# Decoder layer on one core: 18 instead of 22 units of maxima in front, relative scores among the scored units, reordered first key tile

## What was changed

The front has 18 units; of the 20 groups of relative scores 11 (0 to 10) stay in it and 9 go behind the scores of turns 0, 1, 3, 4, 5, 7, 8, 9 and 11. The second key half is divided ahead of the table, and written to memory ahead of the first keys' stacks on the sync queue. The first shift placement goes ahead of the loads of the gate weights, the relative values and w3. The preparation of gate and hidden weights, the turning of values 1, the first tile's projections and the last turning move by a few places. The arithmetic is the same.

```diff
--- before.py
+++ after.py
@@ -85,7 +85,7 @@
 
 LAG = 2
 POTH = LAG + 1
-AHEAD = 22
+AHEAD = 18
 HH = H // 2
 REL_GROUPS = 10
 
@@ -100,15 +100,11 @@
     [("fold", 0)],
     [("kT", 0)],
     [("kT", 1)],
-    [("rel", 10), ("rel", 11)],
     [("xv", 0)],
     [("xv", 1)],
-    [("rel", 12), ("rel", 13)],
-    [("rel", 14), ("rel", 15)],
-    [("rel", 16), ("rel", 17)],
-    [("rel", 18), ("rel", 19)]]
-
-REL_BEHIND = {}
+    [("rel", 10)]]
+
+REL_BEHIND = {0: 11, 1: 12, 3: 13, 4: 14, 5: 15, 7: 16, 8: 17, 9: 18, 11: 19}
 
 
 PAIRS = [step for steps in STEPS_BEHIND for step in steps if step[0] in ("rel", "fold") or step[1] == 0]
@@ -122,7 +118,7 @@
 
 
 
-TURN_BANK = (7, 2, 2, 2, 2, 2, 2, 7)
+TURN_BANK = (7, 7, 2, 2, 2, 2, 2, 7)
 
 EARLY_SHIFTS = (AHEAD - 1) // G
 
@@ -421,8 +417,8 @@
             write_queries(0)
             write_keys(0)
             stack_queries(sp, 0, 0)
+            write_keys(1)
             stack_keys(sp, 0, 0, 0)
-            write_keys(1)
             stack_keys(sp, 0, 1, 0)
             stack_two(sp, 0, 2, 0)
             stack_queries(sp, 1, 0)
@@ -434,10 +430,6 @@
                              (rows[:], vectors.partition_broadcast(P))):
                 sp.dma_start(dst, src).then_inc(ld_cross, 16)
             stack_second_queries()
-            sp.dma_start(g_whole[:, W1:W2], w1).then_inc(ld_gates, 16)
-            sp.dma_start(g_whole[:, W2:], w2).then_inc(ld_gates, 16)
-            sp.dma_start(slide[:], relv).then_inc(ld_slide, 16)
-            sp.dma_start(w3_sb[:], w3.rearrange("(k p) o -> p k o", p=P)).then_inc(ld_w3, 16)
 
             def place_shift(f, half):
                 sp.wait_ge(negm_cut, 4 * f + 2 * half + 2)
@@ -451,9 +443,15 @@
                                  m_way[f, half, ip].rearrange("m (e h) t -> (m e) h t", e=2)
                                  ).then_inc(shift_placed[f][half], 16)
 
-            for f in range(2):
-                for half in range(2):
-                    place_shift(f, half)
+
+            place_shift(0, 0)
+            sp.dma_start(g_whole[:, W1:W2], w1).then_inc(ld_gates, 16)
+            sp.dma_start(g_whole[:, W2:], w2).then_inc(ld_gates, 16)
+            sp.dma_start(slide[:], relv).then_inc(ld_slide, 16)
+            sp.dma_start(w3_sb[:], w3.rearrange("(k p) o -> p k o", p=P)).then_inc(ld_w3, 16)
+            place_shift(0, 1)
+            for half in range(2):
+                place_shift(1, half)
 
             sp.wait_ge(relv_ready, 2)
             for f in range(2):
@@ -830,16 +828,16 @@
                 if u % G == 0 and u >= G:
                     turn_shift(u // G - 1)
             for q in range(UNITS):
+                if q == 31:
+                    turn_probabilities(0, 1)
+                scores(q)
                 if q == 25:
                     attention_out(0)
                 if q == 28:
                     cross_q(0)
-                if q == 31:
-                    turn_probabilities(0, 1)
-                scores(q)
                 if q + AHEAD == UNITS:
                     turn_shift(2 * B - 1)
-                if q in (6,):
+                if q in (6, 10):
                     turn_values(q // G - 1)
                 if q + AHEAD < UNITS:
                     natural(q + AHEAD)
@@ -847,8 +845,8 @@
                     values(q - LAG)
                 if q in REL_BEHIND:
                     relative(REL_BEHIND[q])
-                if q in (11, 14, 18, 22, 26):
-                    turn_values(1 if q == 11 else q // G - 1)
+                if q in (14, 18, 22, 26):
+                    turn_values(q // G - 1)
                 if q in PE_RV:
                     relative_values(0, PE_RV.index(q))
                 if q == 24:
@@ -863,8 +861,8 @@
             cross_values(0)
             values(UNITS - 2)
             values(UNITS - 1)
+            relative_values(1, 1)
             turn_values(2 * B - 1)
-            relative_values(1, 1)
             relative_values(1, 0, (0, 1))
             turn_x(1, 0)
             relative_values(1, 0, (2, 3))
@@ -1083,8 +1081,6 @@
                         copy_cross_values()
                 if u % G == 0 and u >= G:
                     copy_shift(u // G - 1)
-                if u == 18:
-                    copy_gate_weights()
             for q in range(UNITS):
                 if (q + AHEAD) % G == 0 and q + AHEAD <= UNITS:
                     copy_shift((q + AHEAD) // G - 1)
@@ -1097,7 +1093,6 @@
                 if q == 27:
                     copy_q(0)
                 if q == 29:
-                    copy_hidden_weights(0, 0)
                     cross_exp(0, 0)
                     cross_exp(0, 1)
                     copy_probabilities(0, 0)
@@ -1106,8 +1101,12 @@
                 probabilities(q)
                 if q in REL_BEHIND:
                     copy_relative(REL_BEHIND[q])
+                if q == 10:
+                    copy_gate_weights()
                 if q in PE_RV:
                     copy_relative_values(0, PE_RV.index(q))
+                if q == 28:
+                    copy_hidden_weights(0, 0)
                 if q == 30:
                     copy_hidden_weights(0, 1)
             copy_values(2 * B - 1)
@@ -1267,21 +1266,20 @@
                 gp.tensor_tensor(h_part[layer][1][:, c], h_whole[layer][:, c], h_part[layer][0][:, c],
                                  ALU.subtract).then_inc(h_cut[layer], 1)
 
-            for n in range(B):
+            for n in range(EARLY_SHIFTS - 1):
                 cut_shift(n)
-            lower_gate_weights(0)
-            lower_gate_weights(1)
             for q in range(FLAT):
                 flatten(q)
-            for n in range(B, EARLY_SHIFTS):
-                cut_shift(n)
+            cut_shift(EARLY_SHIFTS - 1)
             for q in range(UNITS):
                 if (q + AHEAD) % G == 0 and q + AHEAD <= UNITS:
                     cut_shift((q + AHEAD) // G - 1)
                 keep_border(q)
                 if q + 3 < UNITS:
                     flatten(q + 3)
-                if q == 2:
+                if q in (11, 12):
+                    lower_gate_weights(q - 11)
+                if q == 8:
                     centre_slide()
                 if q == 19:
                     first_residual(0)
@@ -1357,9 +1355,9 @@
 
             cut_projection(0)
             cut_projection(1)
+            cut_projection(2)
             dve.wait_ge(ld_table, 16 * N_TABLE)
             cut_table()
-            cut_projection(2)
             dve.wait_ge(far_ready, 1)
             for f in range(2):
                 last = v.tensor_scalar(far_add[:, B * f:B * f + B, :],
@@ -1546,8 +1544,8 @@
                     add_biases()
             for q in range(UNITS):
                 add_relative(q)
-                if q in (6, 12):
-                    keep_values(q // G - (1 if q == 6 else 2))
+                if q in (6, 10):
+                    keep_values(q // G - 1)
                 if q in (15, 19, 23, 27):
                     keep_values(q // G - 1)
                 if q + AHEAD < UNITS:
@@ -1571,16 +1569,17 @@
                 if q == 28:
                     mask_scores(0, 0)
                     mask_scores(0, 1)
+                if q == 29:
+                    lower_hidden_weights(0, 0)
             keep_values(6)
-            lower_hidden_weights(0, 0)
-            lower_hidden_weights(0, 1)
             moments(1, 0, 0)
             moments(1, 0, 1)
             normed(1, 0, 0)
             normed(1, 0, 1)
+            lower_hidden_weights(0, 1)
+            cut_x(0)
             keep_values(2 * B - 1)
             sum_reciprocal(1)
-            cut_x(0)
             turn_relative(1, 0)
             turn_relative(1, 1)
             gated(0, 0)
```

## The program it belongs to

```python
# x, context: (4, 256, 128) float32; 16 heads of 8 columns
# 1. self attention, as attn_* and the two relative tables (65 x 8) are used:
rel = clip(j - i, -32, 32) + 32
score[b,h,i,j] = (q[b,h,i] . k[b,h,j] + q[b,h,i] . rel_k_emb[rel]) / sqrt(8)
p = softmax(score)
o[b,h,i] = sum_j p * (v[b,h,j] + rel_v_emb[rel])
x1 = layernorm(x + o @ Wo + b_o)
# 2. cross attention over context, one head of 128, with a mask
x2 = layernorm(x1 + softmax(mask(q k / sqrt(128))) v @ Wo + bo)
# 3. ternary network: silu gate (128 -> 512), two gelu layers (512 x 512), out
x3 = layernorm(x2 + w3(gelu(h2(gelu(h1(silu(w1 x2) * w2 x2))))))
```

## Where the time went without the edit

| what | value |
|---|---|
| measured, median of 3 runs (lowest to highest) | 227.04 us (226.97 to 227.65) |
| the profiled execution | 226.39 us, span 224.6 us |
| TensorE matmul busy | 195.4 us, 87% |
| VectorE / ScalarE / GpSimd busy | 156.6 / 124.8 / 103.5 us |
| mean granted TensorE clock | 0.96 of full |
| stretch 41 to 60 us: TensorE, VectorE, ScalarE busy | 17.07, 16.91, 14.04 us of 19.00 |
| stretch 76.5 to 87 us: the same | 7.73, 10.43, 5.42 us of 10.50 |
| stretch 87 to 104 us: the same | 16.57, 7.78, 11.43 us of 17.00 |
| `relative` copies to R (L978), ScalarE | 16 of 1030 ns each |

### Its profile

One profiled execution on the slowest core, in us unless ns is written; L12 is line 12 of the kernel. 1 busy time (PEld: TensorE's weight loads), 2 busy tenths in 40 slices (PEclk: granted clock), 3 DMA queues, 4 the chain that ended last, 5 costly groups with the idle time before them and its releaser, 6 DMA issues.

```text
span 224.6 us, 4815 instructions
## 1 busy us (share of the span) xinstructions
PE 195.4 (87%) x1882; PEld 143.5 (64%) x1882; DVE 156.6 (70%) x351; ACT 124.8 (56%) x198; POOL 103.5 (46%) x156
## 2 busy tenths in 40 slices
PE   7985599998859797999878868999999999999990
PEld 4643357677737464766655646577877888787890
DVE  6798799999698997653988658679583264672024
ACT  4800048749944545785754796496734955654220
POOL 9207354147959484853798715280673030030003
PEclk9996589999997997999999999999999999999999
DMA  5376999910000000002250006020000000010001
GB/s 162 106 206 182 224 294 283 308 50 11 10 1 12 9 3 3 13 12 75 115 187 3 1 3 187 3 93 3 0 0 0 0 4 0 0 47 0 3 0 47
DMA packets 14438, 14.93 MB, mean 66 GB/s; under 512 B 1872, under 2 KB 11344, under 8 KB 14416
## 3 DMA queue, kind: packets, MB, share of 16 engines
q1 hardware_dynamic: 12928, 12.92, 19.6%
q10 hardware_dynamic: 1488, 1.71, 3.2%
HBM read 12.33 MB, written 2.29 MB: 65 GB/s over the span
## 4 chain that ended last, share of the span: by engine, by line
PE 44%; DVE 20%; ACT 10%; SPq 9%; POOL 9%; DMA 4%; issue 3%; POOLq 0%; DVEq 0%; ACTq 0%
PE ps L788 17%; PE ps L691 5%; DVE mq L1379 5%; PE ps L773 5%; PE ps L649 4%; SPq L382 3%; PE ps L629 3%; DMA m_way<-mt 3%; DVE R L1410 3%; ACT R L978 2%; POOL flat L1220 2%; PE ps L733 2%; PE ps L812 2%; PE ps L755 2%; SPq L417 2%
## 5 line engine op out<-in xcount | busy, mean ns | idle before, releaser
L1379 DVE TENSOR_REDUCE mq<-ps 128x2 f32<-128x512 f32 x64 | 41.0, 682 | 4.5 <-PE ps L608 4.3
L788 PE MATMUL ps<-hid,h_upper 128*128 128x512 f32 x128 | 41.0, 402 | 1.1 <-issue 0.5
L608 PE MATMUL ps<-k_st,q_st 128*128 128x256 bf16 x128 | 24.3, 303 | 8.0 <-DMA k_st<-k_way 4.7
L788 PEld LDWEIGHTS ps<-hid,h_upper 128*128 128x128 f32 x128 | 23.4, 188 | 7.3 <-DVE hid L1540 1.0
L788 PE MATMUL ps<-hid,h_lower 128*128 128x512 f32 x64 | 25.0, 390 | 0.0
L994 ACT ACTIVATE poth<-ps 128x512 f32<-128x512 f32 x32 | 19.0, 593 | 10.6 <-DVE ps L1407 10.4
L1235 POOL TENSOR_SCALAR rstd<-mv 128x2 f32<-128x2 f32 x12 | 3.1, 262 | 45.9 <-DVE mv L1483 45.6
L629 PE MATMUL ps<-flat,k_st 128*128 128x128 bf16 x256 | 20.5, 225 | 2.8 <-ACT poth L994 2.2
L1220 POOL COPY flat<-q_st 128x512 bf16<-128x512 bf16 x32 | 22.1, 694 | 0.0
L1410 DVE TENSOR_TENSOR R<-ps,R 128x512 f32<-128x512 f32 x32 | 21.8, 682 | 0.3
L608 PEld LDWEIGHTS ps<-k_st,q_st 128*128 128x128 bf16 x128 | 11.9, 119 | 15.8 <-DVE mq L1379 8.4
(11 more groups left out here) (152 smaller groups left out, 419.8 us busy)
## 6 DMA issues: line engine op xcount, KB each, us to landing
h_whole<-in_h SPq DMA_DIRECT2D x2, 1024.0 KB, 5.1
k_st<-k_way SPq DMA_DIRECT2D x12, 128.0 KB, 4.4
q_way<-q_part SPq DMA_DIRECT2D x4, 192.0 KB, 3.9
k_way<-k_part SPq DMA_DIRECT2D x4, 192.0 KB, 2.9
k_st<-k_way ACTq DMA_DIRECT2D x6, 128.0 KB, 4.6
q_st<-q_way SPq DMA_DIRECT2D x6, 128.0 KB, 4.4
slide<-in_relv SPq DMA_DIRECT2D x1, 768.0 KB, 6.8
xT_sb<-in_xT SPq DMA_DIRECT2D x2, 256.0 KB, 3.1
```

What stands on the lines that cost most here:

```text
L608: last = mm(ps[:, n % 2, e * S:(e + 1) * S], positions(f, b, h), keys(b, h), start=True, stop=True)
L788: last = mm(ps[:, BANKS[f][o], :], h_part[layer][m][:, c:c + P], hid[f][:, layer, a, k, :], start=(k == 0 and n == 0), stop=(k == NO - 1 a ...
L1379: v.tensor_reduce(mq[:, at, h:h + 2], ps[:, n % 2, :].rearrange("p (h j) -> p h j", h=2), AX.X, ALU.max).then_inc(nat_read, 1)
```

## Timing with the edit

New time over old: 0.9745, so faster.

The changed kernel takes 221.17 us (median of 4 runs, 220.99 to 222.14) against 227.01 us before (4 runs, 226.97 to 227.65): 0.9745 of the time, 95% interval 0.9711 to 0.9778, 5.84 us less. The profiled execution took 220.99 us with a span of 219.2 us, 5.4 us less than the span before.

The account below looks back on a forecast made before the run. VectorE was taken to set the pace until the last maxima near 86.6 us, then TensorE. The terms gave 227.0 - 3.7 - 1.3 = 222.0 us; the forecast was 222.2 us, range 219.0 to 225.5.

Parts of the forecast that it names:

- the largest term: Scores around the last maxima: four more units finished before VectorE's last maxima end, 4.5 us net, of which 3.7 us counted.
- VectorE paces the stretch, and four units move into it: Up to the last maxima VectorE sets 2.33 us turns while TensorE waits; four more units' scores, 6.7 us, are then behind.
- The last maxima come 2.2 us later: End of VectorE's maxima, near 86.6 us: 3.2 us of additions, less 1.7 us of idle, plus 0.7 us for a turning.
- one more turning of shifts: Among the scored units: a further turning of shifts falls there and costs an estimated 0.7 us.
- slow clock to move on to later units: TensorE after the last maxima: part of the 4.5 us is slow clock that should meet units 14 and 15; 3.7 kept.
- The net gain of the stretch: Scores up to and behind the last maxima: 6.7 us less 2.2 us leaves 4.5 us, of which 3.7 us kept.
- The reorderings give 1.3 us: Later TensorE work: score matmuls or other work put into waits could give 2.1 us; 1.3 us counted.
- three waits like the 0.71 us before the last turning of values: TensorE waits late in the kernel, to be filled with scores or other work: together 2.1 us possible, 1.3 us counted.
- The keys divided ahead give nothing: Front, keys divided before the table: no gain; first stack issued about 0.9 us later, absorbed by a later DMA wait.
- the start of the additions at 51.5 us: End of the front: with 18 units there, unit 0's additions can begin about 51.5 us instead of 60.59.
- The strongest way to the other side: Nine ScalarE copies of relative scores, 1.03 us each, stretch nine turns from 2.33 to 3.0 us: 6.0 us lost, about 228.0.

## Looking back

### Why the prediction came out right, and which steps of it did not

The prediction was 222.2 us, 219.0 to 225.5, faster with a chance of 0.84; 221.17 us were measured, against 227.01 before. The mechanism of the largest term was right. That the sum came so close is partly luck, as its two gains missed in opposite ways: 3.7 us were expected from the units and 5.0 came, 1.3 us from the reorderings and 0.44 came. The main cause of the gain is this. Maxima on VectorE pace the kernel until about 86.4 us, before and after the change: with 22 units in front the last maxima end at 86.35 us, with 18 at 86.40. But after the change four more units of scores have been computed by then, so that the next scores on TensorE are those of unit 15 at 88.70 us, which came at 95.31 us before, 6.61 us later. With 22 units put back in front, and the rest of the change kept, the kernel took 226.37 us, 0.9956 of the time before, where the whole change has 0.9745. A better TensorE clock is a small part of it: at a mean granted clock of 0.962 to 0.964 the kernel with 22 units took 226.31 to 226.36 us and the changed one 222.14 us, and the other three runs of the changed kernel, with 0.976 and 0.977, 220.99 to 221.31 us. So about 1 us of the 5.84 goes with the clock, an estimate from these runs.

**VectorE paces the stretch, and four units move into it: right.** A turn lasts 2.33 us before and after. The prediction took 6.7 us for four units from the trace before, 6.69 us. With 22 units restored they take 7.12 us, 1.24 us of it a wait for GpSimd, so at full clock and without that wait they are worth 5.9 us. The prediction numbered them 10 to 13; they are 11 to 14.

**"The last maxima come 2.2 us later": wrong, they come 0.05 us later.** The additions of four more units on VectorE were rightly added (3.2 us). Three idle stretches of VectorE paid for them, of 1.36, 0.83 and 0.65 us, 2.84 us together. The prediction took only the first two, left 0.5 us of them, and charged 0.7 us for one more turning of shifts. In fact the first additions follow the maxima without a gap at 50.95 us, and the rows of the added turning carry no wait on VectorE. The 0.65 us stood behind the turning before unit 3, where TensorE's clock had fallen: the mean granted clock from 66 to 71 us was 0.66 before, and is 1.00 after:

```profile
68.75 0.30 DVE L1407 TENSOR_TENSOR ps<-ps,Rx 128x128 f32<-128x128 f32 x1 [0.65 <-PE ps L629]
```

Here are the windows of both kernels for that stretch (columns: stretch and its length, busy us and instruction count of TensorE, weight loads, VectorE, ScalarE, GpSimd, then granted clock, DMA share, GB/s), the kernel before first:

```profile
66.00:71.00 5.00, 4.54 (x59) 3.21 (x58) 4.22 (x9) 2.60 (x5) 4.01 (x7) 0.66 0.02 6
...
87.00:91.50 4.50, 4.35 (x53) 2.96 (x54) 1.89 (x5) 2.60 (x5) 3.20 (x6) 0.62 0.01 4
```

and the changed one:

```profile
66.00:71.00 5.00, 4.54 (x79) 3.75 (x77) 4.95 (x12) 3.53 (x7) 3.40 (x7) 1.00 0.02 5
...
87.00:91.50 4.50, 3.74 (x70) 2.60 (x70) 2.94 (x8) 3.40 (x7) 3.33 (x7) 1.00 0.02 4
```

The prediction expected slow clock to move on to later units and kept only 3.7 of the 4.5 us for it. It did not recur there: the clock was 1.00 from 87 to 91.5 us, where it had been 0.62.

**The net gain of the stretch: 3.7 us predicted, 5.0 us measured.** The last maxima and the clock both came out better than predicted. But of the 6.61 us at unit 15 some 1.6 us are given back by unit 17, which the prediction did not see. The timeline of the changed kernel, with GpSimd and TensorE, shows it:

```profile
88.05 0.76 POOL L1197 CAST mt<-nmT 16x256 bf16<-16x256 f32 x1 [0.94 <-ACT nmT L983]
...
91.20 0.28 POOL L1225 COPY Rx<-poth 128x128 f32<-128x128 f32 x1
91.43 0.63 POOL L1219 COPY flat<-q_st 128x512 bf16<-128x512 bf16 x1
92.02 0.28 POOL L1225 COPY Rx<-poth 128x128 f32<-128x128 f32 x1
...
92.40 1.94 PE L689 MATMUL ps<-R,slide 128*32 128x256 f32 x32 [1.38 <-ACT R L996]
```

The relative values of the first half need the borders of units 0 to 15, and GpSimd copies those of units 14 and 15 only after its last shift cut, which starts at 88.05 us; the last one ends at 92.30 us and TensorE starts at 92.40. The row names ScalarE as the releaser, but its exponential of unit 15 had ended at 90.71 us. Before, the same cut lay ahead of the borders of units 10 and 11, and the relative values started at 97.44 us right behind other matmuls. The kernel with 22 units restored, at full clock, has a wait of 1.24 us for GpSimd behind the same cut, at the scores of unit 13; in the kernel before, whose TensorE was slow just then (0.62), nothing waited. The Trainium skill, "Perfetto Trace Analysis", section "Tensor Engine Instruction (MATMUL, LD_WEIGHTS)", says that GpSimd, VectorE and ScalarE take their queue strictly in order; the order of the rows above agrees. That this wait would go with another place of the cut is argued from the code's waits and these rows, and was not tried.

**"The reorderings give 1.3 us": wrong, the whole change gives 0.44 us there.** The prediction put scores or other work into three waits like the 0.71 us before the last turning of values. Putting scores into the waits of the first tile's projections costs 1.31 us between unit 24 and the first gate instead of giving any, as the run with the old order of the first tile showed (219.94 us, ratio 0.9734): the scores moved forward wait 1.27 us for an exponential behind the same copy on ScalarE. The last turning behind a block of relative values gives 0.77 us there (run with the old order: 222.20 us, its wait of 0.71 us back). Between the same places the whole change gives 32.24 - 31.80 = 0.44 us. With -1.31 and +0.77 us counted, some 0.98 us come from elsewhere, if the parts add up; the chain of waits of the kernel before has a candidate:

```profile
129.86 0.95 ACT h_upper L1072
130.81 1.55 ACT sc L1036 x7
```

This conversion of a hidden weight stood ahead of the cross exponentials, and the change moves it one unit forward. In the kernel with the old order of the first tile, which keeps that move, it is 128.21 - 109.05 = 19.16 us from the scores of unit 24 to those of unit 31, 0.96 us less than the 20.12 us before the change. The move wasn't undone by itself.

**"The keys divided ahead give nothing": right.** With the table again ahead of the second key half and the first keys' stacks ahead of its write the kernel took 221.60 us, ratio 0.9726 against 0.9745; the first maxima start 1.4 us later with it, and unit 4, which waits for its stacked keys, is within 0.2 us of where it was.

**The early shift placement was not counted as a cost or a gain, but the 18 units need it.** Only the start of the additions at 51.5 us (measured 50.95) assumed it. With the placement put back behind the loads the kernel took 223.69 us, and the scores of unit 0 came 1.97 us later. The small transfer's median from issue to landing from 38 to 60 us is 2.2 us in the changed kernel and 3.7 us before, where the first pair waited behind the loads. The Trainium skill, "DMA: Bandwidth & Descriptors", section "Anatomy of one DMA — SWDGE (gpsimd) path", puts the fixed cost of a transfer at about 2.0 us, told there for another kind of queue; the 2.2 us measured for 24 KB agree with it.

**The strongest way to the other side did not come.** Nine copies of relative scores between the exponentials did not stretch the turns: the additions of units 4 and 5 start 60.73 and 63.06 us, 2.33 us apart. ScalarE is busy 12.80 of the 16 us from 50 to 66 us. The copies cost nothing because VectorE paces these turns. With 18 units in front and all groups kept there, in a tighter packing, the kernel took 230.61 us, 1.0113 of the time before, and VectorE idled 7.94 us in five waits.

### What to carry to other kernels

When one engine paces a stretch to a fixed end, the gain of a reordering is the work of the next bottleneck that fits into that stretch. Count its units there, and count the idle stretches that can pay for what is added; here 2.84 us of idle paid for 3.2 us. Supporting work of other engines is well placed in the paced turns together with the units: 221.17 us, against 230.61 us in the one arrangement tried that left it in front. Before putting a block into a wait, see whether its own input is queued behind what the wait is for: one such move gave 0.77 us, and another one lost 1.31 us.

### What the runs showed of the hardware that was not expected

TensorE's granted clock fell to a mean of 0.66 (between 1.2 and 2.4 GHz) from 66 to 71 us before the change, after it had worked 4.04 us of the 6 us from 60 us on, with no wait longer than 0.62 us, and stayed at 1.00 after the change, when it had worked 5.27 us of the same 6 us. Both kernels with 22 units in front fell there (0.66 and, with the rest of the change, 0.59 from 66 to 71 us). The changed kernel and the four with one other part of it put back had a mean of 1.00 in every stretch looked at from 41 to 200 us. But with 18 units and all groups in the front it was busy 12.83 of 16.5 us from 60 us on, no more than the 13.72 us before the change, and its clock there was 1.00 as well. So the fuller turns are not shown to be what kept the clock up.
